# A graph network kernel on one core: the first stage reordered, sixteen dense products a turn, and a hand-over between stages by one count

## The chip, the cores and the metric

The kernel runs on one core of one Trainium2 chip. The metric is the device time of one execution in microseconds (us), smaller being better. The engines are named as in the profile: PE is TensorE's matmul side and PEld its weight load, DVE is VectorE, ACT is ScalarE, POOL is GpSimd, and SP is SyncE, which here only issues DMAs. A name with a q behind it (SPq, POOLq) is the queue of that engine.

## The reference

There are N = 6250 nodes with D = 96 features and E = 106250 edges, sorted by target node, each with a source, a target, four attributes and a weight.

```python
h = max(layernorm(x), 0)
# layer 0
node = mlp(h, W_node, ...)                    # relu(h @ W + b), normalised over all nodes, then gamma, beta
edge = mlp(edge_attr, W_edge, ...)            # the same, normalised over all edges
message = mlp(concat(h[src], h[dst], edge), W_msg, ...)
x = x + segment_sum(message, dst) + node
# layer 1: two GCN convolutions
h = max(layernorm(x), 0)
h = relu(gcn_conv(h, W1, b1)); h = relu(gcn_conv(h, W2, b2))   # degree-normalised weighted sums of h[src] by dst
out = x + h
```

The mlp of the edges needs mean and variance over all edges before a single message can be formed, so all edges are passed once for their statistics and once more for the messages.

## The kernel before

Edges are padded to 208 quads of 512 edges; 16 quads are a turn, and there are 13 turns. A chunk is four quads, so a turn has chunks 0 to 3. Nodes are 49 tiles of 128 rows in 13 groups of four.

**First phase** (`first_phase`). DVE normalises x by group, PE transposes and multiplies by the source part of W_msg, ACT copies the rows out and SP stores them to the table `gather_tab` in DRAM. POOL sets constants ahead of this, clears `nfT` and `aggT`, and subtracts the first bfloat16 part of the edge attributes from them (L441 to L447). Once the whole table is stored, POOL gathers rows: first those of one chunk of each of the 13 turns, 13 times 16 gathers, which it stores in `stash_tab` (`stash_rows`, L777 and L806). Meanwhile the "target" rows (h by the target part of W_msg) are split in three bfloat16 parts, all three copied by ACT (L576) with two subtractions on DVE (L651), and stored to `p2_tab`; SP stores them only after it has stored three parts of the edge attributes and read back the window bases (L387 to L398). Then comes the edge statistic: for 208 quads SP loads a chunk into one of two buffers of `estack` (L748), PE multiplies (L523), ACT applies bias and relu (L598), DVE takes statistics (L710). WARM = 24 products on data that nobody uses (`busy_products`, L755) stand behind it.

**Messages** (`MessagePass`, in the same phase). Each turn's chunk 0 comes from the stash by SP, its chunks 1 to 3 from 48 gathers on POOL (`gather_rows`), one per tile of 128 edges. POOL may overwrite a chunk once DVE has added the same chunk of the turn before (`add_rows`, L1056, the semaphore add_done). ACT passes into a chunk only when all its four quads have landed (`stage_next`, L851). PE runs per quad the edge product (L923), 4 + 4 products for the message (L941, L942) and 4 for the sums (L952). Each turn begins on PE with REWARM = 8 of the same unused products.

**Later phases.** `between_phase` finishes layer 0 (mean of the messages on DVE, L1468) and makes the normalised rows, the first six groups on ACT (L1454), the other seven on DVE with ACT's relu behind (L292, L1461). `GcnPass` then gathers 14 of 16 quads a turn on POOL (L1138) and makes the other two by dense products with a one-hot matrix. It runs twice, with `second_phase` between the two, and `output_phase` follows. Each phase ends in `end_phase`: POOL clears the semaphores of the phase, and a barrier of all engines follows.

Of the kernel before, what the change touches and what calls it, by code (L numbers as in the profile page):

```python
# [4 lines left out]
ALU = mybir.AluOpType  # L5
# [10 lines left out]
P = 128  # L16
# [49 lines left out]
WARM, REWARM = 24, 8  # L66
# [7 lines left out]
def nth(n):  # L74

    return n + 1 + CREDIT
# [23 lines left out]
def allocate(nc, k):  # L100
# [11 lines left out]
    k.eps = sb("eps", [P, 1])  # L112
    k.zeros = sb("zeros", [W, NS * D], BF16)
# [62 lines left out]
    k.drow = view([2, QC * QE], BF16)  # L176
    k.p2w = view([2 * QC, D], BF16)
# [22 lines left out]
PHASE_SEMS = 94  # L200
# [47 lines left out]
def move_windows(nc, k, move):  # L248
# [17 lines left out]
    end_phase(nc, k)  # L266
# [47 lines left out]
SB = 4  # L314


def first_phase(nc, k, a, ring):
# [4 lines left out]
             "source_done", "copied", "tab_stored", "edge_part", "edge_rest", "parts_stored", "stack_ready",  # L322
             "target_done", "node_done", "nf_done", "part_done", "rest_done", "p2_stored0", "p2_stored1",
             "aff_var", "aff_root", "map_ready", "map_done", "aff_ready", "node_rows", "xs_done",
             "base_ready", "base_stored", "base_back", "span_ready", "span_turned", "clipped", "rel_stored",
             "weights_landed", "flag_done", "stack_clear", "stack_landed0", "stack_landed1", "edge_mm", "edge_act",
# [5 lines left out]
     source_done, copied, tab_stored, edge_part, edge_rest, parts_stored, stack_ready,  # L332
     target_done, node_done, nf_done, part_done, rest_done, p2_stored0, p2_stored1,
     aff_var, aff_root, map_ready, map_done, aff_ready, node_rows, xs_done,
     base_ready, base_stored, base_back, span_ready, span_turned, clipped, rel_stored,
     weights_landed, flag_done, stack_clear, stack_landed0, stack_landed1, edge_mm, edge_act,
     edge_stat, edge_var, edge_root, shift_ready, shift_done, w3e_ready, buffers_ready,
     outside_set, rows_counted, stash_turns, stash_staged) = sems
    p2_stored, landed = (p2_stored0, p2_stored1), (stack_landed0, stack_landed1)
# [5 lines left out]
    NI, CI = NCH // 2, 2  # L345
    QI = CI * QC
# [6 lines left out]
    with nc.Block(no_gpsimd_drain=True) as block:  # L353
        @block.sync
        def _(sp):
# [36 lines left out]
            for i in range(NS):  # L392
                store_part(i)
            for b in range(2):
                sp.wait_ge(base_ready, 1)
                sp.dma_start(k.base_tab[b].unsqueeze(1), k.base_q[:, b:b + 1]).then_inc(base_stored, 16)
            sp.wait_ge(base_stored, 32)
            sp.dma_start(k.base_all[:, :], k.base_tab.rearrange("b q -> (b q)").unsqueeze(0).broadcast_to([P, NQ]))\  # L398
              .then_inc(base_back, 16)
            for g in range(NG):  # L400
                sp.wait_ge(part_done, NS * (g + 1))
                store_rows(sp, k.p2_tab, p2_rows(k, g), g, p2_stored[g % 2])
            sp.wait_ge(clipped, 1)
            sp.dma_start(k.rel_tab.rearrange("(b q) e -> q b e", b=2), k.rel_clip[:, :, :]).then_inc(rel_stored, 16)
            sp.wait_ge(parts_stored, 16 * NS)
            sp.wait_ge(stack_clear, 1)
            with sp.Fori(0, NI) as it:
# [1297 lines left out]
```

## Time and profile before

| | |
|---|---|
| median of 3 runs | 3166.92 us (3165.51 to 3175.9) |
| profiled execution, its own time | 3151.48 us |
| its span | 3149.6 us |
| mean granted TensorE clock | 0.807 of full |
| PE busy | 2706.3 us (86%) |
| POOL busy | 2233.0 us (71%) |
| DVE busy | 1898.9 us (60%) |
| ACT busy | 640.3 us (20%) |

Groups of the profile read: line, engine, operation, output <- inputs, count, then busy time and mean of one, then the engine's idle time just ahead of them and what ended it. In the timeline each row is start, length, engine, line, operation; the bracket is the idle time of the engine ahead of it and what released it. PEclk is the granted clock of TensorE: 1.00 is 2.4 GHz and 0.50 is 1.2 GHz.

### The profile page before, as it was taken

The page shows a single profiled execution, that of the slowest core. Times are in us where ns is not written, and L with a number is a line of the kernel's source. Part 1 is how long each engine was busy: PE and PEld are TensorE (multiplying, and loading weights), DVE is VectorE, ACT ScalarE, POOL GpSimd, SP SyncE. Part 2 cuts the span into 40 slices and gives each one's busy share as a digit, 9 for nine tenths or more (in the row PEclk, how much of TensorE's full clock was granted, in tenths as well). Part 3 has the DMA queues.
Part 4 walks back from the last instruction along what each step waited for, and adds up shares of the span by engine and source line. Part 5 has one row for each costly group of instructions (what it writes and reads, how often), then busy time and mean ns, then how long its engine had stood idle before and what let it go on. Part 6 is the DMA issues. An engine that isn't in the chain of part 4 may idle for free. (4 is left out here: it accounts for less than half of the span.)

```text
span 3149.6 us, 62599 instructions
## 1 busy us (share of the span) xinstructions
PE 2706.3 (86%) x19052; PEld 2193.1 (70%) x19052; DVE 1898.9 (60%) x5946; ACT 640.3 (20%) x1293; POOL 2233.0 (71%) x2341
## 2 busy tenths in 40 slices
PE   5555679999999966999989998897989999899996
PEld 4411469898899955777777777776777777677775
DVE  6566544445544547666666666665666666666665
ACT  3166444345444533200000000003000000000000
POOL 4777777776777743777777777773777777777773
PEclk9955675556555767999999999997998999899997
DMA  5434443334433422222222222222222222222222
GB/s 147 119 109 116 129 110 98 90 98 104 109 97 90 122 54 58 50 45 46 46 49 46 46 46 49 47 43 64 46 45 48 45 45 45 47 45 45 45 45 50
DMA packets 166887, 218.86 MB, mean 69 GB/s; under 512 B 101434, under 2 KB 108062, under 8 KB 166638
## 3 DMA queue, kind: packets, MB, share of 16 engines
q0 software_dynamic: 75088, 122.83, 18.8%
q1 hardware_dynamic: 91566, 94.61, 10.3%
q14 instruction: 96, 0.79, 0.1%
q8 instruction: 25, 0.41, 0.1%
q10 hardware_dynamic: 112, 0.22, 0.0%
HBM read 191.27 MB, written 26.22 MB: 69 GB/s over the span
## 5 line engine op out<-in xcount | busy, mean ns | idle before, releaser
L1138 POOL DMA_INDIRECT gathered<-gather_tab,src_stage x1456 | 1403.2, 964 | 554.1 <-issue 552.9
L777 POOL DMA_INDIRECT gathered<-gather_tab,src_stage x832 | 792.7, 953 | 277.3 <-issue 248.8
L1232 PE MATMUL bank<-work 128*128 128x288 bf16 x5096 | 754.3, 313 | 87.9 <-DVE work L1273 87.9
L1232 PEld LDWEIGHTS bank<-work 128*128 128x128 bf16 x5096 | 539.3, 108 | 263.9 <-DVE work L1273 50.7
L1232 PE MATMUL bank<-work,hot_more 128*128 128x288 bf16 x5096 | 657.8, 286 | 0.8
L1232 PEld LDWEIGHTS bank<-work,hot_more 128*128 128x128 bf16 x5096 | 497.1, 100 | 120.1 <-DVE gathered L1282 3.4
L942 PE MATMUL bank<-w3e,work 128*128 128x96 f32 x1664 | 441.2, 407 | 0.0
L942 PEld LDWEIGHTS bank<-w3e,work 128*128 128x128 f32 x1664 | 394.0, 291 | 45.2 <-issue 39.6
L1247 PEld LDWEIGHTS bank<-work,gathered 128*96 128x96 f32 x3328 | 321.8, 164 | 127.1 <-issue 68.2
L1247 PE MATMUL bank<-work,gathered 128*96 128x42 f32 x3328 | 335.4, 253 | 85.0 <-DMA gathered<-gather_tab,src_stage 66.1
L1273 DVE TENSOR_SCALAR hot_more<-src_rows,node_cols 128x512 bf16<-128x512 int16 x1274 | 400.7, 383 | 7.1 <-issue 6.8
L1314 DVE TENSOR_TENSOR aggT<-aggT,bank 96x42 f32 x416 | 81.1, 195 | 520.6 <-PE bank L1247 484.9
L1273 DVE TENSOR_SCALAR work<-src_rows,node_cols 128x512 bf16<-128x512 int16 x1274 | 394.6, 378 | 0.5
L1185 ACT COPY src_stage<-src_cols 128x16 int32 (+1 forms) x104 | 21.2, 204 | 1745.8 <-DMA gathered<-gather_tab,src_stage 1745.8
L952 PE MATMUL bank<-work 128*98 128x42 f32 x1664 | 263.0, 327 | 30.1 <-ACT work L997 30.1
L952 PEld LDWEIGHTS bank<-work 128*98 128x98 f32 x1664 | 260.3, 253 | 31.4 <-ACT work L997 31.4
L941 PE MATMUL bank<-work 127*128 127x96 bf16 x832 | 218.7, 263 | 6.7 <-DMA work<-p_tab 4.1
L523 PE MATMUL bank<-work,w_edge_stack 96*96 96x512 bf16 x208 | 100.7, 640 | 99.1 <-DMA work<-edge_tab 98.4
L1056 DVE TENSOR_TENSOR work<-gathered,bank 128x384 f32<-128x384 f32 x208 | 114.5, 551 | 112.5 <-PE bank L942 99.4
L997 ACT ACTIVATE work<-work 128x384 f32<-128x384 f32 x208 | 109.1, 524 | 349.5 <-DVE work L1056 349.1
L710 DVE BATCH_NORM_STATS2 edge_stats<-work 96x512 f32 x208 | 127.8, 677 | 68.9 <-ACT work L598 68.7
L1293 DVE TENSOR_TENSOR work<-work,weight_cols 128x168 f32<-128x168 f32 x416 | 139.0, 334 | 50.1 <-DVE work L1289 3.3
(170 smaller groups left out, 2111.2 us busy)
## 6 DMA issues: line engine op xcount, KB each, us to landing
gathered<-gather_tab,src_stage POOLq DMA_INDIRECT x2288, 2.5
work<-rel_tab SPq DMA_DIRECT2D x52, 512.0 KB
work<-edge_tab SPq DMA_DIRECT2D x104, 144.0 KB
src_land<-in_src_by_quad SPq DMA_DIRECT2D x56, 256.0 KB, 3.4
stash_tab<-gathered POOLq DMA_DIRECT2D x13, 768.0 KB, 4.6
gathered<-stash_tab SPq DMA_DIRECT2D x13, 768.0 KB
gather_tab<-rows SPq DMA_DIRECT2D x36, 192.0 KB
work<-p_tab SPq DMA_DIRECT2D x208, 23.6 KB
```

What stands on the lines that cost most here:

```text
L710: dve.bn_stats(tile_of(k.edge_stats, n), edge_buffer(k, q)).then_inc(edge_stat, 1)
L777: pool.indirect_dma_start(k.gathered[:, t, :], None, k.gather_tab, bass.IndirectOffsetOnAxis(ap=k.src_stage[:, t:t + 1], axis=0)).then_inc ...
L941: pe.matmul(out, k.onehotT[0:KW, q % 2, e], k.p2w[0:KW, slot, :], start=True, stop=False)
L942: ins = pe.matmul(out, k.edgeT[:, q % 2, e], k.w3e[:, :], start=False, stop=True)
L952: ins = pe.matmul(k.bank[4 + q % 2][0:D + 2, 0:W], k.msg[:, q % 2, j, 0:D + 2], k.onehot[:, q % 2, j, :], start=(j == 0), stop=(j == TQ - 1))
L997: act.activation(k.msg[:, q % 2, :, 0:D], k.pre[:, q % 2, :, :], ACT.Relu).then_inc(self.relu_done, 1)
L1056: dve.tensor_tensor(k.pre[:, q % 2, :, :], k.gathered[:, q * TQ:(q + 1) * TQ, :], k.bank[2 + q % 2][:, 0:TQ * D].rearrange("p (j d) -> p j ...
L1138: pool.indirect_dma_start(k.gathered[:, t, :], None, k.gather_tab, bass.IndirectOffsetOnAxis(ap=k.src_stage[:, t:t + 1], axis=0))\
L1232: ins = pe.matmul(k.bank[2 + j][:, 0:NS * D], k.hot_blocks[i % 2][:, b, j * P:(j + 1) * P], k.parts[:, block, :, :].rearrange("p s d -> p ...
L1247: ins = pe.matmul(k.bank[s % 2][0:D, 0:W], k.gathered[:, q * TQ + j, :], k.pass_onehot[:, s % 2, j, :], start=(j == 0), stop=(j == TQ - 1))
L1273: ins = dve.tensor_scalar(k.hot_blocks[i % 2][:, b, :], k.src_rows[:, h, :], k.node_cols[:, block:block + 1], None, ALU.is_equal)
L1293: dve.tensor_tensor(hot, hot, k.weight_cols[:, ds(row * TQ, TQ)].unsqueeze(2).broadcast_to([P, TQ, W]), ALU.mult)\
```

## The change

- REWARM is 16 instead of 8.
- In the first phase POOL no longer clears the 32 rows of `nfT` (only row 96 is set to one, ahead of the other constants) nor `aggT`, and no longer subtracts the first edge part. DVE does the subtraction after the last group is normalised; ACT clears `aggT` and the edge buffers after its target parts. Products that read those rows now take 97 or 98 of them.
- The target parts are split on two engines and skewed by a group: ACT copies parts 0 and 1, DVE writes the third part in one subtraction. The relu of the node features moves from DVE to ACT.
- SP stores two edge parts, the bases, then the target rows from group 0 on; the bases are read back behind group 2 and the third edge part is stored behind group 4. Edge columns have four buffers (two are the space of `drow`), the loop has 13 turns of 16 quads, and the first four loads are issued before the window table is stored. DVE clips the windows ahead of the node sums. The 24 products stand ahead of the shift product.
- In `between_phase` ACT sums 3350 of the 6250 columns of `aggT`, and groups 6 and 7 are normalised by ACT.
- Three phases end in a count: POOL clears the semaphores and increments one, and the other engines wait for it.

```diff
-WARM, REWARM = 24, 8
+WARM, REWARM = 24, 16
...
-def end_phase(nc, k):
+def end_phase(nc, k, once=True):
     nc.gpsimd.sem_clear(range(k.phase_sems[0].num, k.phase_sems[-1].num + 1))
-    nc.all_engine_barrier()
+    if once:
+        k.phases_done += 1
+        nc.gpsimd.sem_inc(k.phase_over, 1)
+        for eng in (nc.sync, nc.tensor, nc.scalar, nc.vector):
+            eng.wait_ge(k.phase_over, k.phases_done)
+    else:
+        nc.all_engine_barrier()
...
+            link(pool.memset(k.nfT[D:D + 1, :], 1.0))
+            link(pool.memset(k.zero[:, :], 0.0))
...
-            for t in (k.aff_lhs[:, :, :], k.nfT[D:P, :]):
-                link(pool.memset(t, 0.0))
-            link(pool.memset(k.nfT[D:D + 1, :], 1.0))
-            pool.wait_ge(edge_part, 1)
-            pool.tensor_tensor(k.w_edge[:, :], k.w_edge[:, :], k.w_edge_parts[:, 0, :], ALU.subtract).then_inc(edge_rest, 1)
-            pool.tensor_tensor(k.edge_raw, k.edge_raw, k.edge_parts[:, 0, :], ALU.subtract).then_inc(edge_rest, 1)
-            link(pool.memset(k.aggT[:, :], 0.0))
+            link(pool.memset(k.aff_lhs[:, :, :], 0.0))
             pool.sem_inc(sums_cleared, 1)
...
+            sp.wait_ge(parts_stored, 16 * NS)
+            sp.wait_ge(stack_clear, 2)
+            for c in range(RC):
+                load_stack(sp, k, c, c).then_inc(landed[c], 16)
             sp.wait_ge(clipped, 1)
...
+            for t in k.stack_words:
+                act.copy(t, k.zero[0:KE, 0:1].broadcast_to([KE, QC * QE])).then_inc(stack_clear, 1)
+            act.copy(k.aggT[0:D + 2, :], k.zero[0:D + 2, 0:1].broadcast_to([D + 2, NPAD])).then_inc(sums_zeroed, 1)
...
+            edge_rests(0)
+            for g in range(NG + 1):
+                if g < NG:
+                    dve.wait_ge(part0_done, g + 1)
+                    dve.tensor_tensor(residual(k, g), residual(k, g), k.p2_piece[:, g % 2, 0:n, 0, :], ALU.subtract)
+                if g > 0:
+                    dve.wait_ge(part1_done, g)
+                    dve.tensor_tensor(k.p2_piece[:, (g - 1) % 2, 0:n, 1, :], residual(k, g - 1),
+                                      k.p2_piece[:, (g - 1) % 2, 0:n, 2, :], ALU.subtract).then_inc(part_ready, 1)
+                if g == 1:
+                    edge_rests(1)
...
+            act.activation(k.rows[0:D, 0:NB, :].rearrange("p b d -> p (b d)")[:, 0:N - SHARE], k.aggT[0:D, SHARE:N],
+                           ACT.Copy, accum_out=c[:, 23:24]).then_inc(half_summed, 1)
...
-            link(dve.tensor_reduce(c[:, 16:17], k.aggT[0:D, 0:N], AX.X, ALU.add))
+            link(dve.tensor_reduce(c[:, 16:17], k.aggT[0:D, 0:SHARE], AX.X, ALU.add))
```

## Rows read from the trace of the kernel before

**Rows 1.** Busy time by stretch: bounds, length, busy of each engine, PEclk, DMA.

```profile
350.00:1149.00 799.00, 760.09 (x4441) 679.76 (x4441) 396.82 (x1243) 350.83 (x653) 591.91 (x624) 0.60 0.40 102
430.00:450.00 20.00, 18.61 (x181) 17.08 (x179) 15.00 (x50) 12.13 (x23) 15.12 (x17) 1.00 0.46 117
562.00:624.00 62.00, 62.00 (x320) 56.60 (x320) 29.96 (x93) 26.26 (x49) 46.98 (x50) 0.50 0.41 102
...
1219.00:2134.00 915.00, 828.38 (x6806) 661.03 (x6805) 600.49 (x2022) 52.68 (x163) 692.80 (x728) 0.95 0.22 47
2174.00:3106.00 932.00, 846.45 (x6800) 668.64 (x6799) 595.74 (x2021) 38.74 (x112) 710.38 (x728) 0.92 0.22 46
158.00:347.00 189.00, 100.68 (x208) 35.26 (x208) 127.28 (x208) 124.72 (x208) 139.87 (x158) 0.50 0.42 116
```

**Rows 2.** Waits of POOL from 346 to 1160 us: total, times, longest.

```profile
POOL gathered L777 <- issue: 189.4, 619, 1.1
POOL gathered L777 <- DVE work L1056: 17.7, 4, 8.1
```

**Rows 3.** Timeline of POOL in the first 70 us.

```profile
11.05 5.32 POOL L442 MEMSET nfT<- 1x6272 f32 x1
...
33.59 6.47 POOL L446 TENSOR_TENSOR work<-work 128x3328 f32<-128x3328 f32 x1
40.01 5.33 POOL L447 MEMSET aggT<- 128x6292 f32 x1
63.24 0.20 POOL L796 COPY src_stage<-src_cols 128x16 int32<-128x16 int32 x1 [17.90 <-DMA gather_tab<-rows]
64.37 4.48 POOL L777 DMA_INDIRECT gathered<-gather_tab,src_stage  x1 [0.94 <-POOL src_stage L796]
```

**Rows 4.** Timeline of DVE in the same stretch.

```profile
9.83 6.67 DVE L292 TENSOR_SCALAR gathered<-xs,scale,shift 128x96 f32<-128x96 f32 x4
...
32.76 12.69 DVE L292 TENSOR_SCALAR gathered<-xs,scale,shift 128x96 f32<-128x96 f32 x4 [1.46 <-PE bank L471]
...
49.15 1.05 DVE L292 TENSOR_SCALAR gathered<-xs,scale,shift 128x96 f32<-128x96 f32 x4 [1.27 <-PE bank L471]
...
64.18 3.61 DVE L646 TENSOR_TENSOR work<-work 128x3328 f32<-128x3328 f32 x1
```

**Rows 5.** Timeline of PE in the same stretch.

```profile
35.46 1.06 PE L471 MATMUL bank<-ident,gathered 128*96 128x128 f32 x4
...
45.51 1.09 PE L471 MATMUL bank<-ident,gathered 128*96 128x128 f32 x4 [7.34 <-DVE gathered L292]
...
48.05 1.06 PE L471 MATMUL bank<-ident,gathered 128*96 128x128 f32 x4
```

**Rows 6.** Timeline of PE: blocks of unused products.

```profile
355.85 8.21 PE L755 MATMUL bank<-rel_clip,w_edge_stack 96*96 96x512 bf16 x24
...
689.58 3.63 PE L755 MATMUL bank<-rel_clip,w_edge_stack 96*96 96x512 bf16 x8
...
757.42 3.63 PE L755 MATMUL bank<-rel_clip,w_edge_stack 96*96 96x512 bf16 x8
...
795.81 1.91 PE L755 MATMUL bank<-rel_clip,w_edge_stack 96*96 96x512 bf16 x8
```

**Rows 7.** Timeline of the stage between, DVE first, then ACT.

```profile
1173.26 0.56 DVE L1467 COPY sq_sum<-bank 128x384 f32<-128x384 f32 x1 [9.41 <-issue]
1173.73 6.65 DVE L1468 TENSOR_REDUCE aff<-aggT 96x1 f32<-96x6250 f32 x1
...
1209.56 6.08 DVE L292 TENSOR_SCALAR rows<-xs,scale,shift 128x96 f32<-128x96 f32 x25 [0.15 <-DVE shift L1511]
...
1199.21 8.70 ACT L1454 ACTIVATE rows<-xs,shift,scale 128x96 f32<-128x96 f32 x24 [2.13 <-DVEq L1513]
...
1215.44 0.69 ACT L1461 ACTIVATE rows<-rows 128x384 f32<-128x384 f32 x2 [0.44 <-DVE rows L292]
```

**Rows 8.** Timeline of POOL in the second GCN pass: one gather.

```profile
2534.28 2.56 POOL L1138 DMA_INDIRECT gathered<-gather_tab,src_stage  x1 [0.30 <-issue]
```

More of the change, by code:

```diff
@@ L516, in _ @@
             pe.wait_ge(xs_done, NG)
-            with pe.Fori(0, NI) as it:
-                for q in range(QI):
-                    n = it * QI + q
+            with pe.Fori(0, NIT) as it:
+                for q in range(QR):
+                    n = it * QR + q
                     if q % QC == 0:
@@ L570, in _ @@
             rows_out(NG - 1)
-            act.wait_ge(edge_rest, 2)
-            edge_parts(k, act.copy, 1).then_inc(edge_part, 1)
-            def part(g, s, place):
-                n = len(group(g))
-                act.copy(k.p2_piece[:, g % 2, 0:n, place, :], residual(k, g)).then_inc(part_done, 1)
-            for g in range(NG):
-                act.wait_ge(target_done, g + 1)
-                after(act, p2_stored[g % 2], 16 * (g // 2))
-                part(g, 0, 0)
-                if g == 1:
+            for g in range(NG + 1):
+                if g < NG:
+                    n = len(group(g))
+                    span = columns(g)
+                    act.wait_ge(target_done, g + 1)
+                    after(act, p2_stored[g % 2], 16 * (g // 2))
+                    act.copy(k.p2_piece[:, g % 2, 0:n, 0, :], residual(k, g)).then_inc(part0_done, 1)
+                    act.wait_ge(node_done, g + 1)
+                    act.activation(k.nfT[0:D, span], k.bank[6 + g % 2][0:D, 0:span.stop - span.start], ACT.Relu,
+                                   bias=col(k, "L0_gnn_b_node")).then_inc(nf_done, 1)
+                if g > 0:
+                    n = len(group(g - 1))
+                    act.wait_ge(rest_done, g)
+                    act.copy(k.p2_piece[:, (g - 1) % 2, 0:n, 2, :], residual(k, g - 1)).then_inc(part1_done, 1)
+                if g == 0:
+                    act.wait_ge(edge_rest, 2)
+                    edge_parts(k, act.copy, 1).then_inc(edge_part, 1)
+                if g == THIRD_PART:
@@ new lines, in _ @@
+            edge_rests(0)
+            for g in range(NG + 1):
+                if g < NG:
+                    n = len(group(g))
+                    dve.wait_ge(part0_done, g + 1)
+                    dve.tensor_tensor(residual(k, g), residual(k, g), k.p2_piece[:, g % 2, 0:n, 0, :], ALU.subtract)\
+                       .then_inc(rest_done, 1)
+                if g > 0:
+                    n = len(group(g - 1))
+                    span = columns(g - 1)
+                    dve.wait_ge(part1_done, g)
+                    dve.tensor_tensor(k.p2_piece[:, (g - 1) % 2, 0:n, 1, :], residual(k, g - 1),
+                                      k.p2_piece[:, (g - 1) % 2, 0:n, 2, :], ALU.subtract).then_inc(part_ready, 1)
+                    dve.wait_ge(nf_done, g)
+                    ins = dve.bn_stats(k.node_stats[:, g - 1, :], k.nfT[0:D, span.start:min(span.stop, N)])
+                if g == 1:
+                    edge_rests(1)
@@ L705, in _ @@
             dve.sem_inc(edge_stat, CREDIT)
-            with dve.Fori(0, NI) as it:
-                for q in range(QI):
-                    n = it * QI + q
+            with dve.Fori(0, NIT) as it:
+                for q in range(QR):
+                    n = it * QR + q
                     dve.wait_ge(edge_act, nth(n))
@@ L1525, in _ @@
             scales(1)
-            for g in halves[1]:
+            for g in range(MIXED, NG):
                 for b in group(g):
```

144 lines of the change are left out of this document (72 added, 72 removed).

## The prediction, made before the changed kernel ran

> **What bounds the kernel now.** I read the busy time by stretch first, because the shares of the whole span mix four stages. In the messages (350 to 1149 us) PE is busy 760 of 799 us at a mean granted clock of 0.60, POOL 592 with its 624 gathers [rows 1]. Neither number says which engine sets the end, so the waits of POOL come next: its 619 gaps of 0.3 us between two gathers are its own issue, and only 17.7 us in four waits are spent on another engine, DVE's addition of the gathered rows [rows 2]. A gather and its gap are 1.25 us, 48 of them 60 us a turn, and 13 turns 780 of the 799. So POOL's queue sets the end of this stage, all but those 17.7 us, and POOL is a chain without a hole back to 63.24 us, where the last rows of the first table have landed [rows 3]. Everything on PE, ACT, DVE and SP between 63 and 350 us (target parts, edge statistic) lies beside that chain.
>
> Where do the 17.7 us come from? Between 562 and 624 us PE is busy all 62 of 62 us at 0.50, that is at 1.2 GHz; between 430 and 450 it runs at 1.00 [rows 1]. The starts of two blocks of eight unused products, 689.58 and 757.42, lie one turn apart, 67.84 us [rows 6], where POOL needs 60. At the low clock PE loses 7.8 us a turn to POOL until POOL's ring is full and POOL waits. The block at 757.42 took 3.63 us, the one at 795.81 only 1.91 [rows 6]: the clock rose in the turn between, which took 38.4 us. So a turn at the full clock is far shorter than POOL's, and a block of eight raises the clock in some turns and not in others.
>
> The two GCN passes are POOL's too: 728 gathers of 1.25 us are 910 us, against 915 and 932 us [rows 1].
>
> **The change part by part.** First, the start of POOL's gathers. Four normalisations on DVE take 1.05 us when nothing disturbs them, but 6.67 at 9.83 us and 12.69 at 32.76 [rows 4]. The first ends when POOL's memset of nfT ends (11.05 + 5.32 = 16.37), the second when its memset of aggT ends (40.01 + 5.33 = 45.34), right behind its subtraction [rows 3]: DVE stands still while POOL works through its long instructions. The change takes these off POOL (one memset of 5.3 us remains, moved ahead of the other constants, so that it should end before the first normalisation at 9.83). The first stall gives 6.67 - 1.05 = 5.6 us, of which I take 5.0, since POOL's constants are now later and some short ones fall beside it. The second gives what PE idles there, 7.34 us ahead of its transposes at 45.51 [rows 5]; the other 4.3 of the 11.6 are slack of DVE, since PE needs 2.5 us a group (48.05 - 45.51) [rows 5]. Together 12.3 us. Bounds: 7.3 (the first stall stays because DVE then meets the shifted constants or waits for x) and 5.6 + 7.3 = 13.
>
> What is moved onto other engines: the first edge subtraction, now DVE's 3.61 us [rows 4] behind its last normalisation, is done about 2 us before POOL starts; the second falls among the gathers, as one does now. Clearing aggT and the edge buffers on ACT is about 6292 + 2 x 2048 columns, by POOL's 5.33 us for 6292 [rows 3] some 9 us, behind the target parts and ahead of the edge loop. The reordered SP queue, the skewed parts and the four buffers shorten only the part beside POOL: the edge loop takes 189 us for 208 quads now, and DVE's own work in it is 127 [rows 1], so with loads in time it should take about 135. Even if it began no earlier than now it would end at 158 + 135 = 293 us. I cost all this at nothing: POOL's message gathers begin with the stretch of rows 1 at 350 us, 338 then, and their first chunk of 16 is issued at 358, which leaves 65 us of cover for the edge map and chunk 0; the loads that SP issues earlier or later have the same cover. If it were gone, the price would be what lies beyond 358.
>
> A rule of the Trainium skill (SBUF — State Buffer, section "SBUF: two separate sides") speaks against the move: a DVE operation with two inputs in SBUF and a GpSimd operation that reads SBUF exclude each other for a whole instruction. The trace has one such pair: the first gather took 4.48 us and ended 1.06 us behind DVE's subtraction (64.37 + 4.48 against 64.18 + 3.61) [rows 3, 4], which is also what a first call would look like. By the rule the sum would lose one 3.6 us if both subtractions met gathers; by the other reading nothing.
>
> Second, REWARM 16. A product costs 3.63 / 8 = 0.45 us at the low clock and 0.24 at the full one [rows 6]. Eight more cost 1.9 to 3.6 us a turn, 25 to 47 in all, on PE. The block of 24 took 8.21 us, less than 24 x 0.45 = 10.9 [rows 6], so the clock rose within it, while a block of eight raises it only at times. I take it that sixteen raise it nearly every time. A block then takes between 16 x 0.24 = 3.9 and 16 x 0.45 = 7.3 us, I take 6. Counted from the landing of chunk 3: four quads at the low clock 16 us ((67.84 - 3.63) / 16 = 4.0 each), the block 6, chunk 0 at full clock 8.7 ((38.4 - 3.6) / 16 = 2.2 each), together 31; chunk 1 has landed at 20 and is done at 40, when chunk 2 lands. PE is level with POOL in each turn, and POOL never waits: the 17.7 us go. The extra products lie beside gathers (PE then idles about 11 us before chunk 3 and may fall back to the low clock, where 4 us a quad still beats POOL's 5). Bounds: 17.7 gained, or 47 lost to POOL's waits if the clock doesn't follow.
>
> The Trainium skill (TensorE: Matmul & The Clock Gate, section "Part 1: The HAM clock gate") says that the throttled state is the default and that sustained activity releases it. The block of 24 agrees; a rule that any busy PE is released would not, as the 62 busy us at 0.50 show.
>
> Third, between the layers: DVE sums 2900 of 6250 columns; by 6.65 us for all [rows 7] that is 3.1, ACT's 3350 at the same rate 3.6 beside it, and an addition 0.2: 2.9 saved, bounds 0 and 3.5. At the end DVE normalises 17 tiles instead of 25, 6.08 x 17 / 25 = 4.1, while ACT does eight at 8.70 / 24 = 0.36, 2.9 us [rows 7]; ACT's relus then follow. I take 1.7 of the 1.95, bounds 0 and 1.95. POOL's gathers wait for these rows, so both are on the path.
>
> Fourth, three hand-overs by a count. A barrier needs one hop more than a count; a hop from one engine to another is 0.44 us here [rows 7]. 3 x 0.44 = 1.3; the bounds are 0 and 3 us each of the 9.41 us in which DVE stands idle at such a place [rows 7], most of which the branch and the flag take, as they do after.
>
> **The sum**: 12.3 + 17.7 + 2.9 + 1.7 + 1.3 = 35.9, say 36. The profiled execution took 3151.5 us (span 3149.6 and 1.9 around it) and would take 3115.5. The median of the runs shown is 15.4 above it. One thing in the trace has that size: the second GCN pass is 17 us longer than the first for the same work [rows 1], with single gathers of 2.56 us [rows 8] and no wait between them, so a pass has two paces. If the timed runs had both passes at the slow one, the change keeps that: 3166.9 - 36 = 3131. If the excess was PE's lag in the messages, which is luck of the clock now, it vanishes: 3115. The first is nearer; I predict **3128 us**.
>
> **Rivals.**
> A. PE sets the pace (the slower side). Sixteen products don't hold the clock up, each turn pays 3.6 us more at 67.84, and POOL, whose ring is full after three or four turns, passes on what PE loses. It decides from the point where the clock rises in fewer than about one turn in four. For it: PE is busy for 62 us on end and the clock stays low [rows 1]. Against: 24 did it. Price: 13 x 3.6 = 47, less 12.3 + 5.9: +29, 3196 us.
> B. The lag goes only in part: the clock rises in every other turn or so, which leaves POOL waits of about 10 us: 3131 + 10 = 3141 us.
> C. The port rule or a late load keeps POOL's start: DVE and POOL still exclude each other over the shifted memset and the two subtractions. Gain 12.3 falls to 5 and 3.6 more are lost: 3131 + 11 = 3142 us. For it: both stalls in the trace are of this kind. Against: every remaining long POOL instruction ends before DVE's first normalisation.
> D. The excess of the timed runs was lag of PE, or a GCN pass falls into the fast pace: 3131 - 16 = 3115 us.
> E. The edge statistic comes onto the path (four loads at once, clearing on ACT). It would have to be 65 us later than I put it; then 3160 or more.
>
> **How the numbers follow.** Forecast 0.54; A 0.05; B 0.11; C 0.10; D 0.18; E 0.02. A measurement of this kernel tells about 0.3%, 9.5 us, from no change. The forecast, B, C and D are all faster by more; of the slow edges of B and C about 0.03 falls within 0.3%. So 0.91 faster, 0.04 the same, 0.05 slower. The range takes in D with a little more of the GCN pace (3101) and B and C (3148).
>
> **What would show it.** POOL's first gather near 51 us instead of 64.37. DVE's normalisations at 1.05 a group of four, without a 6 or 12 us one. Blocks of 16 lasting 4 to 7 us, with PEclk 1.00 behind each of them, and starts of turns 60 us apart. POOL's waits on DVE's addition of gathered rows at zero, its last message gather near 1118 instead of 1147.8. The edge loop ending before 290 us with PE idle for tens of us behind it. DVE's reduce at about 3.1 us. If turns are over 65 us apart, the prediction is wrong in its second step; if POOL starts after 57 us, in its first; if the two GCN passes differ by 15 us or more from those of before, the total misses for a reason that I have only bounded.

## The result, and the profile after

The changed kernel takes 3081.9 us (median of 4 runs, 3076.0 to 3086.2) against 3171.4 us of the kernel before (4 runs, 3165.5 to 3193.7, three of them those of the table ahead of the prediction). The measured ratio is 0.975, 95% interval 0.971 to 0.979; the two medians by themselves give 0.972. It is faster, as forecast, but by twice as much as forecast (79 us by the ratio, 89.5 by the medians, instead of 39), and the time lies below the range of 3101 to 3148. The profiled execution took 3076.0 us, its span 3074.3; the span before was 3149.6. The 75 us between the two spans are what has to be found.

Busy time by stretch of the changed kernel (columns as in [rows 1]: the messages, the two GCN passes, the edge loop):

```profile
294.00:1110.00 816.00, 693.42 (x4510) 603.52 (x4508) 380.52 (x1228) 340.01 (x650) 613.50 (x652) 0.68 0.37 101
1174.00:2090.00 916.00, 824.93 (x6802) 657.05 (x6801) 602.41 (x2021) 51.74 (x161) 694.21 (x728) 0.96 0.19 47
2123.00:3041.00 918.00, 834.35 (x6797) 662.64 (x6796) 601.14 (x2021) 38.78 (x112) 696.45 (x728) 0.94 0.19 46
148.00:273.00 125.00, 111.60 (x216) 33.52 (x215) 123.75 (x209) 120.97 (x208) 93.62 (x106) 0.50 0.38 131
```

PE no longer fills the messages: 693 of 816 us, at a mean granted clock of 0.68 instead of 0.60. The edge loop took 125 us instead of 189 and ended 55 us before the first message gather (328 us), so the stage beside POOL stayed hidden, as the prediction has it. The waits of POOL in the messages:

```profile
POOL gathered L800 <- issue: 189.1, 618, 1.1
...
POOL gathered L800 <- DVE work L1079: 0.9, 3, 0.3
```

The 17.7 us of [rows 2] are 0.9. The blocks of products, PE's timeline:

```profile
404.01 6.28 PE L778 MATMUL bank<-rel_clip,w_edge_stack 96*96 96x512 bf16 x16
...
464.19 6.91 PE L778 MATMUL bank<-rel_clip,w_edge_stack 96*96 96x512 bf16 x16
```

Twelve of these lie 60.0 to 60.5 us apart, where [rows 6] has 67.84, and take 5.4 to 6.9 us. The start of POOL and, below it, DVE's timeline in the first 50 us:

```profile
39.78 0.64 POOL L819 COPY src_stage<-src_cols 128x16 int32<-128x16 int32 x1 [28.64 <-DMA gather_tab<-rows]
41.33 1.17 POOL L800 DMA_INDIRECT gathered<-gather_tab,src_stage  x1 [0.92 <-POOL src_stage L819]
...
46.54 3.98 POOL L800 DMA_INDIRECT gathered<-gather_tab,src_stage  x1 [0.30 <-issue]
```

```profile
10.52 1.05 DVE L302 TENSOR_SCALAR gathered<-xs,scale,shift 128x96 f32<-128x96 f32 x4
...
36.75 3.61 DVE L668 TENSOR_TENSOR work<-work 128x3328 f32<-128x3328 f32 x1
...
46.10 3.60 DVE L668 TENSOR_TENSOR work<-work 128x3328 f32<-128x3328 f32 x1
```

The stalls of 6.67 and 12.69 us in [rows 4] are gone, and POOL starts 23 us earlier than in [rows 3], where 12 were forecast. One gather was held beside DVE's second subtraction, as one was in the kernel before. Last, the waits at the last hand-over, in the kernel before (from 3100 us on) and in the changed one:

```profile
DVE gathered L1634 <- PE bank L1548: 15.4, 2, 14.9
...
PE bank L1548 <- issue: 13.1, 1, 13.1
```

```profile
DVE gathered L1669 <- issue: 4.6, 1, 4.6
...
PE bank L1583 <- POOLq L216: 2.0, 1, 2.0
```

The start of each gather on POOL cuts the span into pieces that add up. This table has them for every profiled execution, in us. "Messages" runs from the start of POOL's first gather of all to the start of the last of its 832, so the gathers of the stash and the edge statistic beside them are in it; "to GCN" goes on from there to the start of the first GCN gather, and so on. "Before" is three executions and "changed" two; the others are the experiments below. The profiled execution of e2 is the slowest of its six runs.

| execution | first gather | messages | to GCN | pass 1 | to pass 2 | pass 2 | to the end |
|---|---|---|---|---|---|---|---|
| before | 64.4 | 1083.4 | 71.8 | 913.4 | 41.1 | 931.0 | 44.5 |
| before, h1 | 62.7 | 1086.0 | 87.8 | 913.0 | 45.0 | 912.9 | 44.4 |
| before, h2 | 62.9 | 1092.0 | 69.4 | 912.0 | 41.2 | 912.8 | 44.4 |
| changed | 41.3 | 1068.5 | 64.5 | 915.2 | 33.4 | 917.9 | 33.7 |
| changed, g3 | 41.3 | 1068.9 | 64.4 | 913.3 | 32.5 | 929.0 | 33.6 |
| e1 | 47.2 | 1068.1 | 68.6 | 913.5 | 41.2 | 914.1 | 41.3 |
| e2 | 48.1 | 1100.7 | 91.5 | 911.3 | 33.3 | 919.6 | 36.5 |
| e3 | 61.7 | 1078.9 | 80.5 | 924.8 | 36.7 | 913.0 | 37.0 |
| e4 | 58.8 | 1067.2 | 71.3 | 914.3 | 41.1 | 928.4 | 41.3 |
| h3 | 64.3 | 1067.4 | 66.7 | 916.3 | 34.4 | 912.5 | 33.6 |
| f1 | 48.3 | 1067.8 | 64.5 | 918.3 | 32.8 | 918.0 | 34.5 |
| f2 | 62.9 | 1100.1 | 84.6 | 919.4 | 40.1 | 919.2 | 44.6 |
| f3 | 45.2 | 1067.1 | 63.9 | 915.1 | 33.1 | 911.2 | 36.7 |
| f4 | 62.7 | 1067.0 | 63.9 | 920.2 | 32.7 | 912.5 | 33.6 |
| g1 | 49.6 | 1068.2 | 68.1 | 916.3 | 33.8 | 911.6 | 33.3 |
| g2 | 41.9 | 1064.9 | 64.2 | 918.5 | 32.9 | 913.8 | 33.5 |
| g4 | 48.2 | 1067.9 | 69.3 | 915.2 | 40.8 | 914.5 | 41.2 |

From the first line to the fourth: 23.0 in the start, 14.9 in the messages, 7.3, 7.7 and 10.8 in the three hand-overs, 13.1 in the second pass, less 1.8 in the first.

### The profile page after: what moved, and what is told of

Same layout as the page of the kernel before. It is cut to its first block and busy times, and to the rows that moved or that the text cites. A ratio compares the mean times of both kernels' runs of the same rounds, so it can differ in the third digit from the quotient of the medians.

```text
span 3074.3 us, 62621 instructions
## 1 busy us (share of the span) xinstructions
PE 2646.1 (86%) x19156; PEld 2109.8 (69%) x19156; DVE 1865.3 (61%) x5927; ACT 642.0 (21%) x1304; POOL 2206.0 (72%) x2338
## 5 line engine op out<-in xcount | busy, mean ns | idle before, releaser
L1255 PE MATMUL bank<-work 128*128 128x288 bf16 x5096 | 739.4, 309 | 92.4 <-DVE work L1296 92.4
L1255 PEld LDWEIGHTS bank<-work 128*128 128x128 bf16 x5096 | 531.4, 107 | 261.3 <-DVE work L1296 50.2
L1270 PE MATMUL bank<-work,gathered 128*96 128x42 f32 x3328 | 335.5, 253 | 82.3 <-DMA gathered<-gather_tab,src_stage 69.3
L965 PE MATMUL bank<-w3e,work 128*128 128x96 f32 x1664 | 381.8, 365 | 0.0
L965 PEld LDWEIGHTS bank<-w3e,work 128*128 128x128 f32 x1664 | 341.6, 254 | 29.4 <-issue 23.1
L975 PE MATMUL bank<-work 128*98 128x42 f32 x1664 | 234.1, 304 | 97.9 <-ACT work L1020 97.9
L975 PEld LDWEIGHTS bank<-work 128*98 128x98 f32 x1664 | 226.6, 224 | 103.6 <-ACT work L1020 103.6
L964 PE MATMUL bank<-work 127*128 127x96 bf16 x832 | 201.5, 242 | 32.7 <-DMA work<-p_tab 28.6
L1316 DVE TENSOR_TENSOR work<-work,weight_cols 128x168 f32<-128x168 f32 x416 | 138.6, 333 | 48.2
L964 PEld LDWEIGHTS bank<-work 127*128 127x128 bf16 x832 | 125.7, 151 | 50.6 <-issue 33.2
L1008 ACT ACTIVATE work<-bank,wpack 96x512 f32<-96x512 f32 x208 | 139.9, 673 | 84.0 <-PE bank L946 81.7
```

The costliest lines, as they stand in the source:

```text
L964: pe.matmul(out, k.onehotT[0:KW, q % 2, e], k.p2w[0:KW, slot, :], start=True, stop=False)
L965: ins = pe.matmul(out, k.edgeT[:, q % 2, e], k.w3e[:, :], start=False, stop=True)
L975: ins = pe.matmul(k.bank[4 + q % 2][0:D + 2, 0:W], k.msg[:, q % 2, j, 0:D + 2], k.onehot[:, q % 2, j, :], start=(j == 0), stop=(j == TQ - 1))
L1008: act.activation(k.edgeT[0:D, q % 2, :], k.bank[q % 2][0:D, :], ACT.Relu, bias=col(k, "L0_gnn_b_edge")).then_inc(self.edge_relu, 1)
L1255: ins = pe.matmul(k.bank[2 + j][:, 0:NS * D], k.hot_blocks[i % 2][:, b, j * P:(j + 1) * P], k.parts[:, block, :, :].rearrange("p s d -> p ...
L1270: ins = pe.matmul(k.bank[s % 2][0:D, 0:W], k.gathered[:, q * TQ + j, :], k.pass_onehot[:, s % 2, j, :], start=(j == 0), stop=(j == TQ - 1))
```

## Experiments

Timed experiments stand against the kernel before run in the same job.

**e1, the barrier back.** On the changed kernel:

```diff
-def end_phase(nc, k, once=True):
+def end_phase(nc, k, once=False):
```

> The changed kernel with the all-engine barrier put back at the end of every phase, nothing else. Theory H (the hand-over is what my sum mis-sized: in the two traces the time from POOL's last gather of one phase to its first of the next, or to the end, shrank by 7.3, 7.7 and 10.8 us, of which only some 5 belong to the summing and normalising of the step between): the three hand-overs grow by about 20 us together, the kernel takes 3100 to 3105 us. The prediction's own sizing (one hop of 0.44 us each): 1.3 us, 3083 us. If 3083, the shortening of the hand-overs comes from what stands around them and not from the barrier.

Measured: 3092.9 us, ratio 0.980 (0.975 to 0.985), below the 3100 to 3105 that were expected. Time alone is too uncertain to size the barrier; the table can: 68.6, 41.2 and 41.3 against 64.5, 33.4 and 33.7, together 19.5 us. The waits at the last hand-over of e1:

```profile
DVE gathered L1669 <- issue: 12.5, 1, 12.5
...
PE bank L1583 <- PEq L223: 9.6, 1, 9.6
```

What ends PE's wait is its own queue, at the line of the barrier. The trace also records what a queue does between its engine's instructions (register, semaphore, branch and DRAIN instructions, which the busy times leave out), and these records show why. From POOL's clear of the semaphores on, at the last hand-over of e1 (us, duration in ns):

```
0.0    597       GpSimd  EVENT_SEMAPHORE_RANGE_CLEAR   line 216
0.123  13        Tensor  DRAIN                         line 223
0.631  7237      GpSimd  DRAIN                         line 223
7.990  17        GpSimd  EVENT_SEMAPHORE (release)     line 223
```

The four other engines' DRAINs take under 0.02 us and POOL's 7.24. In e1, h1, h2, e4, f2 and the first profile alike POOL's DRAIN takes 3.99 us at the first hand-over, 7.25 at the second and 7.24 at the third. That is 18.5 us in all; with the count there is no DRAIN at these places.

**e2, 8 products in the changed kernel.**

```diff
-WARM, REWARM = 24, 16
+WARM, REWARM = 24, 8
```

> The changed kernel with 8 instead of 16 unused products a turn of the message stage. The prediction's step (PE's lag at the low clock is all of POOL's wait): turns of the low clock of 67 to 68 us return, POOL waits 15 to 18 us on DVE's addition of the gathered rows, the kernel takes 3097 to 3100 us. Rival L (the clock is a matter of luck and of what else the first stage now does; the earlier end of the edge loop gives PE a lead): under 5 us of waits, 3082 to 3087 us. Rival A of the prediction in reverse (16 products themselves cost POOL something): faster than 3080.

Measured: 3107.6 us, ratio 0.984 (0.979 to 0.989), runs from 3090 to 3143. POOL's waits in the messages, and two of PE's blocks:

```profile
POOL gathered L800 <- DVE work L1079: 35.6, 6, 8.1
```

```profile
410.27 3.63 PE L778 MATMUL bank<-rel_clip,w_edge_stack 96*96 96x512 bf16 x8
478.11 3.63 PE L778 MATMUL bank<-rel_clip,w_edge_stack 96*96 96x512 bf16 x8
```

The first seven turns are 67.84 us long, each with a block of 3.63: in none of them did the clock rise. POOL waits 35.6 us, and what PE has still in the ring when the last gather is issued costs 27 us more (91.5 against 64.5 to the first GCN gather). Against the changed kernel that is 59 us in this execution, the slowest of the six, and 26 in the medians. Rivals L and A fall. The mechanism is the predicted one; the waits are twice the 15 to 18 us expected, and the median lies above the 3097 to 3100 expected.

**e3, the count alone**, on the kernel before: `end_phase` of the change, nothing else.

> The kernel before with the hand-over by a count alone. Theory H: 20 to 22 us less than the kernel before, the idle time of DVE at the three hand-overs 5 us each instead of 9.4, 12.9 and 14.9. The prediction's sizing: 1.3 us less, the idle times within 0.5 us of what they were.

Measured: 3112.8 us, ratio 0.985 (0.981 to 0.990). The table has 36.7 for 41.1 and 37.0 for 44.4; POOL's DRAINs are gone. DVE stands idle for 4.7, 6.8 and 7.3 us at the three hand-overs, where 5 each were expected; at the second and third a branch on PE lasts 3.2 and 3.9 us (last section). The timed gain of 44 us is more than the 18.5 of the DRAINs, and 20 to 22 were expected. PE's lag and the pace of the passes vary beside it from execution to execution, as h1 and h2 show. The granted clock of e3's six runs is 0.792 to 0.804 (median 0.800), that of the eleven runs of the kernel before 0.781 to 0.799 (0.790), so PE had the full clock for more of the time. Why, and whether that is the rest of the gain, isn't shown.

**e4, 16 products alone**, on the kernel before: `REWARM` from 8 to 16.

> The kernel before with 16 unused products a turn alone. The prediction's step: POOL's waits of 17.7 us in the message stage go, 15 to 18 us less than the kernel before, turns 60 us apart, blocks of 16 lasting 5 to 7 us. Rival P (the message stage of the changed kernel is shorter for another reason than the products, such as the shorter edge loop ahead of it): less than 5 us gained, POOL's waits remain above 10 us.

Measured: 3118.4 us, ratio 0.987 (0.983 to 0.992). POOL's wait on DVE's addition is 1.2 us, the messages take 1067.2 instead of 1083.4: 16.2 us, as sized from that profile. The median is 39 us below the kernel before, where 15 to 18 were expected. Rival P falls: the edge loop here is the old one.

**f4, POOL's long work back**, on the changed kernel:

```diff
-            link(pool.memset(k.nfT[D:D + 1, :], 1.0))
...
-            link(pool.memset(k.aff_lhs[:, :, :], 0.0))
+            for t in (k.aff_lhs[:, :, :], k.nfT[D:P, :]):
+                link(pool.memset(t, 0.0))
+            link(pool.memset(k.nfT[D:D + 1, :], 1.0))
+            pool.wait_ge(edge_part, 1)
+            pool.tensor_tensor(k.w_edge[:, :], k.w_edge[:, :], k.w_edge_parts[:, 0, :], ALU.subtract).then_inc(edge_rest, 1)
+            pool.tensor_tensor(k.edge_raw, k.edge_raw, k.edge_parts[:, 0, :], ALU.subtract).then_inc(edge_rest, 1)
+            link(pool.memset(k.aggT[:, :], 0.0))
...
+            act.wait_ge(sums_cleared, 1)
...
-            edge_rests(0)
```

> The changed kernel with POOL's long instructions put back to where they were: both clears of nfT, the first subtraction of the edge parts and the clear of aggT. The prediction's step (DVE stands still while they run): normalisations of 6.7 and of 11 to 13 us return, the first gather comes 12 to 15 us later than in executions of the changed kernel with the same clock in this stage (41.3 at the full clock, 47 to 48 at the low one), so at 54 to 62 us, and the kernel takes 9 to 15 us more. Rival: the earlier start comes from the reordered queues, first gather still at 41 to 48 us.

Measured: 3103.1 us, ratio 0.985 (0.980 to 0.990), 21 to 24 us over the changed kernel, where 9 to 15 were expected. DVE's timeline in f4:

```profile
10.34 6.31 DVE L302 TENSOR_SCALAR gathered<-xs,scale,shift 128x96 f32<-128x96 f32 x4
...
28.14 15.73 DVE L302 TENSOR_SCALAR gathered<-xs,scale,shift 128x96 f32<-128x96 f32 x16
```

Both stalls are back and the first gather stands at 62.7, 13 to 16 us behind the executions with the changed start and the low clock (47.2 to 49.6) and 21 us behind the two in which the clock was up (41.3). The reordered queues have no share in it.

**f3, the source stage warmed and the first subtraction early**, on the changed kernel:

```diff
-            pe.wait_ge(packed_landed, 16)
...
+                if g == 0:
+                    pe.wait_ge(packed_landed, 16)
...
+            warm_source(pe, k, 36)
             turn(0)
+            warm_source(pe, k, 14)
...
+            edge_rests(0)
             dve.wait_ge(dst_landed, 32)
...
-            edge_rests(0)
```

`warm_source` issues the given number of unused products of `ident` by `ident` into bank 7.

> The changed kernel with two edits of the source stage. First, 36 unused products on PE ahead of the first transposes and 14 between the first two groups. Theory K (from the traces so far: POOL starts at 41.3 us where the transposes of the source stage ran 0.60 us a group of four, and at 47.2 and 48.1 where most ran 1.06): POOL's first gather at 39 to 42 us in this and any execution, against 41 to 48. Rival: PE isn't what this stage waits for, first gather at 44 us or later. Second, DVE's first subtraction of the edge parts moved ahead of its work on the target numbers, so that it ends before POOL's first gather. By the reading that DVE's subtraction holds a gather (3.98 us beside the 3.60 us subtraction): the gather of 3.98 us is gone and no gather of the first 60 us is over 1.6 us, 3.0 us less. By the other reading (something of the first five gathers themselves): the fifth gather still takes 3.98. The time falls by 3 to 9 us.

Measured: 3074.3 us, ratio 0.976 (0.971 to 0.980). Of PE's timeline, and then of DVE's and POOL's at 48 us:

```profile
19.10 0.60 PE L481 MATMUL bank<-ident,gathered 128*96 128x128 f32 x4
19.54 1.03 PE L491 MATMUL bank<-wpack,nfT 96*128 96x96 f32 x8
23.63 1.09 PE L481 MATMUL bank<-ident,gathered 128*96 128x128 f32 x4 [3.06 <-DVE gathered L302]
```

```profile
47.80 3.61 DVE L664 TENSOR_TENSOR work<-work 128x3328 f32<-128x3328 f32 x1
47.93 4.29 POOL L809 DMA_INDIRECT gathered<-gather_tab,src_stage  x1 [0.30 <-issue]
```

Two misses. The products raised the clock (transposes at 0.60 from 11.75 us), but the granted level fell to 0.50 at 22.3 us, in the 3 us in which PE waited for the next part, and the gathers began at 45.2. And the held gather is still there: it was the second subtraction that held it, not the one I had moved (in the changed kernel the first, at 36.75, ends before POOL starts).

**g2, both mended.** f3, with 24 more products ahead of the fifth group and the second subtraction in eight pieces with a wait between each two:

```diff
+                    if g + 1 == FILL:
+                        warm_source(pe, k, 24)
                     turn(g + 1)
...
+                for c in range(PIECES):
+                    ins = dve.tensor_tensor(k.edge_raw[:, lo:hi], k.edge_raw[:, lo:hi], k.edge_parts[:, i, lo:hi],
+                                            ALU.subtract)
+                    if c + 1 < PIECES:
+                        link(ins)
```

> The changed kernel with the warm products and the early first subtraction of the run f3, 24 more unused products ahead of the fifth group's transposes (where the clock fell in f3 behind 4 us without work on PE), and DVE's second subtraction of the edge parts cut into 8 pieces with waits between them. If the idle stretch let the clock fall: transposes of 0.60 us from there on too, first gather at 39 to 42 us instead of 45.2. If DVE's subtraction holds gathers: instead of one gather of 4.0 to 4.3 us none over 1.6 in the first 60 us, 3 us less. Together 5 to 9 us less than the changed kernel in the same call with a low clock, about 3072 us. If neither: 3078 or more.

```profile
20.48 5.55 PE L794 MATMUL bank<-ident 128*128 128x128 f32 x48
25.87 0.60 PE L483 MATMUL bank<-ident,gathered 128*96 128x128 f32 x4
```

```profile
45.75 4.96 DVE L673 TENSOR_TENSOR work<-work 128x416 f32<-128x416 f32 x8
45.90 1.24 POOL L822 DMA_INDIRECT gathered<-gather_tab,src_stage  x1 [0.30 <-issue]
```

Both effects come: the clock stays up, the first gather is at 41.9, and none is held. The subtraction itself takes 4.96 us instead of 3.60, off the path. 3069.8 us (3068.6 to 3076.7), ratio 0.974 (0.969 to 0.978), against 3079.4 of the changed kernel in the same job (0.977, 0.971 to 0.982). The intervals overlap, so the time alone doesn't tell the two apart. In the table the messages are 3.6 to 4.0 us shorter than in the changed kernel, and the start is early in the one execution that was profiled. Its six runs lie between 3068.6 and 3076.7, those of the changed kernel between 3073.2 and 3091.5.

**f1 and f2, DVE's runs cut**, in the changed kernel and in the one before:

```diff
             for b in range(BATCH):
...
+                if b in (1, 3):
+                    ins.then_inc(self.run_link, 1)
+                    dve.wait_ge(self.run_link, it * (2 * NGQ) + 2 * i + (b + 1) // 2)
```

What they test is visible in the kernel before. DVE and POOL around the gather of [rows 8], and a second place:

```profile
2534.69 0.18 DVE L1314 TENSOR_TENSOR aggT<-aggT,bank 96x42 f32 x1
2534.80 1.92 DVE L1273 TENSOR_SCALAR work<-src_rows,node_cols 128x512 bf16<-128x512 int16 x7
```

```profile
1484.15 2.06 DVE L1273 TENSOR_SCALAR work<-src_rows,node_cols 128x512 bf16<-128x512 int16 x7
1484.59 0.98 POOL L1138 DMA_INDIRECT gathered<-gather_tab,src_stage  x1 [0.30 <-issue]
```

Either the run of seven takes 1.92 us and the gather is held to its end (2534.28 + 2.56 = 2536.84, the run ends at 2536.72), or the gather takes its 0.94 to 0.98 and the run is stretched to 2.06 or more. In the twelve passes of six traces (before, changed, e1 to e4) 71 gathers took over 1.3 us, and every one of them began between 0.6 us before and 0.45 behind the start of such a run. 1904 gathers began so, so most of them were not held.

> The changed kernel; in the GCN passes each run of seven TENSOR_SCALARs on DVE (1.92 us back to back) is cut by two waits on DVE's own last result, behind the second and the fourth. Theory X (the second pace of a pass comes from single gathers that start within 0.5 us of such a run and are held until the run of seven ends, 0.94 us becoming 1.6 to 2.6): a held gather can last at most until the next cut, so no gather of a pass is over 1.8 us, the excess over 0.96 us a gather falls below 3 us a pass (it is 3 to 23 in the traces so far), both passes take 910 to 913 us, the time falls by 3 to 10 us and spreads less. Rival M (the long gathers come from memory or from the descriptors' queue and stand beside DVE's runs by accident): they remain, one a turn in some passes. Rival D2 (the cuts slow DVE until it sets the pace): passes over 920 us with POOL waiting on PE or DVE.

> The kernel before with the same two cuts in each run of seven. Theory X: the second pass takes 910 to 914 us instead of 931, and the time falls by 10 to 25 us if the timed executions of the kernel before were in the slow pace of at least one pass, as I had supposed in the prediction; by under 5 us if they weren't. Rival M: no change of the passes.

Measured: 3083.3 us, ratio 0.978 (0.973 to 0.982), and 3164.6 us, ratio 1.002 (0.998 to 1.006). The mechanism is confirmed, and rival M falls: in both kernels no gather of a pass is over 1.23 us. The expected gain isn't there: 255 gathers of the two passes of f1 take 0.97 to 1.3 us (52 in the changed kernel), and all four passes come out at 918.0 to 919.4, in the middle of the 911 to 931 of the others. Many short holds replaced a few long ones. And f2, no faster than the kernel before, rules out that its timed executions had both passes at the slow pace as a rule: that would have shown as 23 us, and its interval ends at 7. A single slow pass would be worth 5 us here and isn't ruled out.

**g1, the step between the layers back**: `between_phase` of the kernel before in the changed one.

> The changed kernel with the step between message and GCN put back as it was (DVE sums all 6250 columns, normalises 25 of the 49 tiles). The prediction's step: from POOL's last message gather to its first GCN gather 64.3 + 4.6 = 69 us instead of 63.9 to 64.5, and the kernel 4.6 us slower. Rival: one of the two terms was hidden, 66 to 67 us.

Measured: 68.1 us to the first GCN gather against 63.9 to 64.5: 3.6 to 4.2, where 4.6 were predicted. By time, 3080.5 and 3079.4, it can't be told.

**g3, the changed kernel again.**

> The changed kernel once more, beside the others of this call. Both readings of its source stage (clock up at 20 us, first gather at 41; clock low, first gather at 47 to 48) may show; message stage without waits of POOL, POOL's last message gather 1067 to 1069 us behind its first; passes between 911 and 920 us; 3075 to 3090 us.

3079.4 us (3073.2 to 3091.5). The same program had its second pass at 929.0 us here and at 917.9 in the first profile: the pace differs from one execution to the next.

**g4, two barriers in a row**, on the changed kernel (one execution):

```diff
-def end_phase(nc, k, once=True):
+def end_phase(nc, k, once=False):
...
         nc.all_engine_barrier()
+        nc.all_engine_barrier()
```

> The changed kernel with two all-engine barriers in a row at the end of every phase. In the traces with one barrier, POOL's DRAIN in it takes 3.99, 7.25 and 7.24 us, in every execution, and these 18.5 us are what the count saves. Theory W (the DRAIN waits for something that the indirect gathers have left behind on POOL): the second DRAIN of each pair is under 0.5 us, and the kernel takes 1 to 3 us more than with one barrier (3094 in the profiled span), 3095 to 3097. Theory Z (a DRAIN of POOL has a fixed price): the second ones take 4 and 7 us again, 3112 or more.

POOL's DRAINs of the second barriers take 0.034 us each, those of the first 3.99, 7.25 and 7.25; span 3097.2. Theory Z falls: the price is of something that POOL's work in the stage has left behind, not of a barrier. That it is the gathers, as theory W has it, fits POOL's DRAIN at the very start of the program, ahead of any gather, which takes 0.18 to 0.19 us; but no run has a stage with other work on POOL and no gathers, so it isn't shown.

**h1, h2, h3.** Two more profiled executions of the kernel before, and its version with the count and 16 products.

> The kernel before, one more profiled execution. Theory U (the first profile caught PE's lag in the message stage at its low end): from POOL's first message gather to its first GCN gather 1160 to 1200 us, against 1155 in the first profile, with over 18 us of waits on DVE's addition of gathered rows or a later end of the stage behind the last gather. Rival V (the first profile was typical): 1150 to 1158 us.

> The kernel before, a further profiled execution. Theory U: 1160 to 1200 us from POOL's first message gather to its first GCN gather, and not the same as in the other execution. Rival V: 1150 to 1158 us again.

> The kernel before with the hand-over by a count and 16 unused products a turn, and nothing else. By the sizes found so far: message stage up to the first GCN gather 1134 to 1136 us, hand-overs 19 us shorter, POOL's start and the step between the layers as before, so the changed kernel's time plus 15 plus 4 us: 3098 to 3103 us, and a spread of the runs like the changed kernel's (some 20 us) instead of 50 to 60. If the reordered first stage had another share in the gain (a lead of PE, for instance): 3110 or more.

POOL's waits in the messages of h1:

```profile
POOL gathered L777 <- issue: 187.6, 613, 1.1
POOL gathered L777 <- DVE work L1056: 20.8, 10, 8.1
```

From POOL's first gather to its first GCN gather h1 takes 1173.9 us, h2 1161.4, the first profile 1155.2 (and e3 1159.4, f2 1184.7): theory U. With 16 products e4 and h3 take 1138.5 and 1134.1. h3 took 3099.6 us, ratio 0.984 (0.978 to 0.989), as expected, with runs from 3088 to 3113 where those of the kernel before in that job lie between 3129 and 3197.

## Why the prediction was wrong in size

**Start of POOL: right in mechanism, short by some 3 us and by the clock.** 12.3 us were forecast; f4 shows 13 to 16 us at the low clock. The profile's 23 hold another 6 to 8, since in the changed kernel's two executions the source stage rose to 2.4 GHz (transposes of 0.60 us for four, 1.06 at 1.2 GHz) and stayed up, in five others of the same start not, or in part. The granted clock agrees: 1.00 from 20.3 to 44.2 us in the changed kernel's first profile, 0.50 from 29.4 to 39.6 in e1, whose transposes take 1.06 us there. I had read PE's 2.5 us a group [rows 5] as the stage's pace; it is that at 1.2 GHz only, and 1.31 at 2.4. The rival reading of the 4.48 us gather was right: DVE's subtraction holds a gather (3.98, 4.29, and 1.24 once it is cut). I had costed the moved subtractions at nothing, and that holds: one gather is held in the kernel before (4.42 to 4.48 us in three executions) and one in the changed one, some 3 us each, which g2 gets back.

The Trainium skill (SBUF — State Buffer, section "SBUF: two separate sides") has a rule for this: a DVE operation in a two-port mode, or one with two SBUF inputs beside a GpSimd operation that reads SBUF, and the GpSimd operation exclude each other for a whole instruction, and GpSimd can't write the descriptors of its DMAs while DVE is in a two-port mode. The held gathers of the passes agree with it if DVE's TENSOR_SCALARs run in such a mode, which no record tells, with one addition: seven short instructions back to back held a gather for the 1.92 us of all seven. The same page infers that `tensor_tensor`, even with two SBUF inputs, doesn't stop the writing of descriptors. Here it did: beside DVE's TENSOR_TENSOR of 3.60 us a gather took 3.98 and 4.29 us, and 1.24 once that operation was cut in pieces. The measurement decides.

**REWARM: right in mechanism, 17.7 us mis-sized.** Its signs came: turns of 60 us, blocks of 5.4 to 6.9, waits gone. But 17.7 was the lag of one execution, and of that only the part in POOL's waits. What PE has still to do when the last gather is issued ("to GCN" in the table) is lag too. Up to the first GCN gather e4 gains 17 us on the first profile, 23 on h2 and 35 on h1; against f2 it is 46, and e2 loses 59 to the changed kernel. The excess of the timed median over the profile, for which I had taken a slow pass, may have been this lag: the case that I had named in rival D and given 0.18.

**The hand-overs: the step that failed.** I had priced a barrier as one hop of 0.44 us more than a count, 1.3 us for three, and put the upper bound at 3 us each, since "the branch and the flag" should take most of the 9.41 us of DVE's gap [rows 7]. In DVE's gaps of 9.4, 12.9 and 14.9 us at the three hand-overs of the first profile, POOL's DRAIN is 3.99, 7.25 and 7.24 us. That is 18.5 us instead of 1.3, and each of the three lies above the upper bound. No row excluded that: the whole gap was the upper end, and the records of POOL's queue had the DRAIN in it. At the last hand-over 3.6 more went, which aren't the count's: PE's branch there lasts 3.9 us in all three executions of the kernel before and 0.34 in the changed one, and with 16 products alone (e4, where the barrier stays) it is 0.34 too.

**The step between the layers**: 4.6 predicted, 3.6 to 4.2 measured (g1).

**The passes.** I added 15 us to the forecast because a pass "has two paces" and the timed runs should have had the slow one twice. The cause of the slow passes is found, the held gathers, but there aren't two paces: passes lie between 911 and 931 us by how many gathers are held. h1 and h2 have both passes at 912 to 913, and f2 gained nothing. That addition was wrong, and the second pass's 13.1 us in the comparison of the two profiles are luck: g3 gives 11 of them back.

**The sum, with measured terms.** Over the means of the three executions of before and the two of after: start 22.0, messages 18.4, to GCN 11.9, to pass 2 9.5, end 10.8, passes -6.0: 66.6 us. Of the 72.6 outside the passes about 15 are the start, 7 its clock, 18.5 the DRAINs, 3.6 PE's last branch and 4 the step between. The products are 22, which is what this leaves of the messages and of "to GCN"; e4 against the same three executions gives 25. Some 2.5 are left, at the second hand-over.

The timed ratios of 0.975 and 0.977 stand for 79 and 74 us, each to within some 14 us. They put more on the products than the traces do. By its ratio e4 is 40 us below the kernel before, of which 3 are PE's last branch, and h3 is 52 below it, of which 22 are the DRAINs and that branch: 30 to 37 us for the products. From h3 to the changed kernel it is 18 to 20 us more, the start and the step between. This suggests that the timed executions of the kernel before lost more to PE's lag than the three profiled ones did. It isn't settled: no trace of a timed execution exists, and e3, with 44 us for the count alone, doesn't fit the same sum.

## What to carry to other kernels

Before a hand-over is priced by hops, read the queue's own records in the gap: the all-engine barrier here waits 4 to 7 us for POOL to drain behind its gathers, the semaphore that POOL raises doesn't. A wait read from one profile of an engine that lags at a low clock is a sample, not a size: add what that engine has still queued at the end of the stage, and look at a second execution. And where two engines hold each other up, as DVE and POOL do here, a mean hides it: which one is held changes from one meeting to the next (71 of 1904 gathers), and can repeat turn after turn.

## What the runs showed of the hardware that I had not expected

- POOL's DRAIN behind indirect gathers: 7.24 to 7.25 us behind a GCN pass, 3.99 behind the messages (whether the last gather was issued 15 or 33 us before), 0.034 when it follows another DRAIN. It isn't the time since the last gather, then, that sets it; what does is open. At each of the three places it is the same to 0.02 us in seven executions of five kernels.
- PE's branch in front of a stage takes 0.33 to 0.44 us or 3.2 to 3.9 us. At the first hand-over it is 3.4 to 3.9 in all executions. At the last it was 3.9 in the five executions of the kernel before, e3 and f2, and 0.34 in e4 and h3, which have eight more products a turn; it was 3.3 and 3.8 in e2 and f3, and 0.34 in all other versions of the changed kernel. That looks as if the place of the code mattered, but it can't be all: at the second hand-over the same program, the kernel before, had it at 0.34 in two executions and at 3.3 in the third (h1). What decides isn't shown.
- A run of seven back-to-back TENSOR_SCALARs of 1.92 us either holds a gather to its end or is itself stretched to 2.06 to 2.4 us; held gathers in one phase repeated each turn of 71.7 us, without them a turn is 70.0.
- In the source stage of f3 the granted clock fell from 1.00 to 0.50 in an idle stretch of PE of 3 us (transposes of 0.60 us before it and 1.09 behind it). In g2, where unused products filled that stretch, it stayed at 1.00 until 43.8 us.
